# Which operand stays still: a down projection that accumulates rows instead of columns

## The chip, the cores and the metric

One Trainium2 chip, one of its cores. The metric is the device time of one execution in microseconds. Engines are named as the profile names them: PE (TensorE matmul), PEld (its weight loads), DVE (VectorE), ACT (ScalarE), POOL (GpSimd), SP (SyncE, which here only issues DMAs).

## What is computed

Two layers on `x` of 8 batches of 128 rows of 256 values: a long-convolution cross attention, a mixture of experts, a softmax cross attention, and a second mixture of experts, each added to `x` with a gate. The change touches the two expert stages (the second with 32 experts of 176 and a group-limited top 6):

```python
g = jnp.einsum('th,ehm->etm', xf, gate_w)
u = jnp.einsum('th,ehm->etm', xf, up_w)
eo = jnp.einsum('etm,emh->eth', jax.nn.silu(g) * u, down_w)
routed = jnp.einsum('te,eth->th', combine, eo)
shared = jax.nn.silu(xf @ sh_gate_w) * (xf @ sh_up_w) @ sh_down_w
...
x = x + jnp.tanh(g_ffn[1]) * _L1_ffn_ref(_layernorm(x, axis=-1), ...)
```

All experts are computed for all 1024 rows; the combine weight scales the hidden activations before the down projection, so that the down projection sums over experts too.

## The kernel before, in words

An expert stage runs over tiles `t` of 128 hidden units: 12 tiles in the first stage (4 of the shared expert, 8 routed), 47 in the second (3 and 44). The 1024 rows (`T`) stand in two halves of 512 (`HALF`), four batches each (`HB`); the 256 model values in two blocks of 128 (`KT`). float32 products are made of three products of float32r parts: high by high, high by low, low by high.

For each tile and half, `gate_up_half` (matmul on L954) keeps a 128 x 128 block of gate or up weights in the array and streams 512 columns of the transposed, normalised input; gate and up sums land in two PSUM banks. ACT takes silu of the gate (L397), DVE multiplies by the combine weight (L714) and by up (L716), ACT makes the high part `h_hi` (L402), DVE the low part `h_lo` (L721). `hidden_low` bears the semaphore `hlo_done`. Then `down_half` (matmul on L974) keeps 128 x 128 blocks of the down weights and streams the 512 columns of `h_hi` or `h_lo`; its result, transposed (model value by row), accumulates over all tiles of the stage in banks 4 to 7, one for each block and half.

PE's order is written out by hand: gate and up of tile t, then down of tile t - 1, in a hardware loop of two tiles. In the last tiles (L1053 to L1067) the halves are interleaved: gate half 0 of the last tile, down half 0 of the tile before, gate half 1, down half 0 of the last tile (`last`), down half 1 of the tile before, and down half 1 of the last.

Since the result is transposed, it is turned at the stage's end. After each last half ACT copies two banks to SBUF (`out_of_banks`, L407; it stands in ACT's queue between `silu` and `high` of the last tile), and PE transposes them by 128 x 128 blocks into banks 0 to 3 (`to_rows`, L1049), which raises `yT_ready`. `add_pair` (L601) on DVE adds one pair of batches from one bank to `X`; behind the first stage DVE goes on from there with the statistics and the norm of attention, behind the second SP sends each pair out (L299).

PSUM has eight banks. `XBANK` and `LOGITS` say where an expert stage puts the transposed input and the router's logits; banks 0 to 3 hold gate and up, 4 to 7 the output. Routing in the second stage ends in a store of the combine weights to DRAM and loads of them spread over the partitions (L257), for which the first routed tile waits; PE transposes the combine weights on L1029. Attention between the stages uses L1080, L1091, L1092, L1102 and L1115; L1091 is a bf16 matmul of 512 columns, L1102 float32 matmuls of 17.

Of the kernel before, what the change touches and what calls it, by code (L numbers as in the profile page):

```python
# [23 lines left out]
ACT = mybir.ActivationFunctionType  # L24
AX = mybir.AxisListType

P = 128
B, S, D = 8, 128, 256
T = B * S
KT = D // P  # L30
HALF = 512
NHALF = T // HALF
HB = HALF // S
# [21 lines left out]
GU = 2 * KT * P  # L55
# [3 lines left out]
def build(nc, a, out):  # L59
    with ExitStack() as ctx:  # L60
# [11 lines left out]
        ident = sb("ident", [P, P])  # L72
# [26 lines left out]
        def take(*shape):  # L99
# [4 lines left out]
            if len(shape) == 1:  # L104
# [16 lines left out]
        combT = take(T)  # L121
        yT = take(KT, T)
        xT = take(KT, T)
# [46 lines left out]
                 "comb_out", "whi_gu", "whi_d", "first_lo", "wlo_gu", "wlo_d", "gu_done", "down_done", "silu_done",  # L170
                 "sc_done", "h_done", "hhi_done", "hlo_done", "y_bank", "y_copied", "yT_ready", "x_full")
        L = [{name: sem(f"{name}{n}") for name in names} for n in range(2)]
# [19 lines left out]

        XBANK = [[[5, 6], [7, 4]], [[2, 3], [5, 6]]]
        LOGITS = [5, 4]

# [159 lines left out]
        def _(act):  # L355
# [30 lines left out]
            def experts(n, transposed):  # L386
# [8 lines left out]
                def silu(t, h):  # L395
                    act.wait_ge(q["gu_done"], turn(t, h))
                    act.activation(sg[:, h * HALF:(h + 1) * HALF], bank[2 * h], ACT.Silu).then_inc(q["silu_done"], 1)  # L397

                def high(t, k, h):
                    cols = slice(h * HALF, (h + 1) * HALF)  # L400
                    act.wait_ge(q["h_done"], turn(t, h))
                    act.copy(h_hi[k][:, cols], hh[:, cols]).then_inc(q["hhi_done"], 1)  # L402

                def out_of_banks(h):
                    for t in range(KT):
                        act.wait_ge(q["y_bank"], KT * h + t + 1)
                        act.copy(yT[:, t, h * HALF:(h + 1) * HALF], bank[4 + 2 * t + h]).then_inc(q["y_copied"], 1)  # L407

                def step(t, k, landed=None, last=False, split=True):
                    if not last and split:  # L410
                        split_gu(t + 1, 1 - k, landed)
                    act.wait_ge(q["down_done"], t - 1)
                    act.copy(w_hi[k][:, GU:], w_raw[:, k, GU:]).then_inc(q["whi_d"], 1)
                    if last:
                        silu(t, 0)
                        high(t, k, 0)
                        silu(t, 1)
                        out_of_banks(0)
                        high(t, k, 1)
                        out_of_banks(1)  # L420
                        return
                    for h in range(NHALF):
                        silu(t, h)
                    for h in range(NHALF):
                        high(t, k, h)
# [28 lines left out]
                for h in range(NHALF):  # L454
                    act.wait_ge(q["comb_T"], h + 1)
                    act.copy(combT[0:E, h * HALF:(h + 1) * HALF], bank[2 + h][0:E, :]).then_inc(q["comb_copied"], 1)
                for t in range(3, S0):
# [48 lines left out]
        def _(dve):  # L506
# [196 lines left out]
            def hidden(n, t, h, r=None):  # L703
                q, cols = L[n], slice(h * HALF, (h + 1) * HALF)
                dve.wait_ge(q["silu_done"], turn(t, h))
                if not isinstance(t, int) or t > 0:
                    dve.wait_ge(q["hlo_done"], turn_before(t, h))
                if r is None:
                    dve.tensor_tensor(hh[:, cols], sg[:, cols], bank[2 * h + 1], ALU.mult).then_inc(q["h_done"], 1)
                else:  # L710
                    index, slot, landed = r
                    if h == 0:
                        dve.wait_ge(c_in[n][slot], landed)
                    dve.tensor_tensor(hh[:, cols], sg[:, cols], cb[slot][:, cols], ALU.mult).then_inc(q["sc_done"], 1)  # L714
                    dve.wait_ge(q["sc_done"], 2 * index + (h + 1))
                    dve.tensor_tensor(hh[:, cols], hh[:, cols], bank[2 * h + 1], ALU.mult).then_inc(q["h_done"], 1)  # L716

# [112 lines left out]

            y0 = L[0]["yT_ready"]
            add_pair(0, y0, 2, 4)
# [50 lines left out]
            for q in range(B // 2):  # L883
                add_pair(q, L[1]["yT_ready"], 3, 8)


        @block.tensor
        def _(pe):
# [55 lines left out]
            def experts(n, norm, transposed):  # L944
                q, S0, N, E = L[n], SHARED[n], NT[n], EXPERTS[n]

                def gate_up_half(t, k, h):
                    x = slice(h * HALF, (h + 1) * HALF)
                    for g in range(2):
                        m = 0  # L950
                        for c in range(KT):
                            w = slice((g * KT + c) * P, (g * KT + c + 1) * P)
                            for wp, xp in ((w_hi[k], xT_hi), (w_hi[k], xT_lo), (w_lo[k], xT_hi)):
                                mm = pe.matmul(bank[2 * h + g], wp[:, w], xp[:, c, x], start=m == 0, stop=m == 3 * KT - 1)  # L954
                                m += 1
                    mm.then_inc(q["gu_done"], 1)
# [11 lines left out]
                def down_half(t, k, h, first=False, last=False):  # L968
                    pe.wait_ge(q["hlo_done"], turn(t, h))
                    x = slice(h * HALF, (h + 1) * HALF)  # L970
                    for c in range(KT):
                        w = slice(GU + c * P, GU + (c + 1) * P)
                        for m, (wp, hp) in enumerate(((w_hi[k], h_hi[k]), (w_hi[k], h_lo[k]), (w_lo[k], h_hi[k]))):
                            mm = pe.matmul(bank[4 + 2 * c + h], wp[:, w], hp[:, x], start=first and m == 0,  # L974
                                           stop=last and m == 2, skip_group_check=True)
                        if last:
                            mm.then_inc(q["y_bank"], 1)
                    return mm
# [47 lines left out]
                for h in range(NHALF):  # L1026
                    for b in range(h * HB, (h + 1) * HB):
                        c = (b - h * HB) * S
                        mm = pe.transpose(bank[2 + h][0:E, c:c + S], comb[:, b, 0:E], ident[:])  # L1029
                    mm.then_inc(q["comb_T"], 1)  # L1030
# [11 lines left out]

                def to_rows(h):
                    pe.wait_ge(q["y_copied"], KT * (h + 1))
                    for p in range(h * HB // 2, (h + 1) * HB // 2):
                        for b in (2 * p, 2 * p + 1):
                            for t in range(KT):
                                c = (b % 2) * D + t * P
                                mm = pe.transpose(bank[p][:, c:c + P], yT[:, t, b * S:(b + 1) * S], ident[:])  # L1049
                        mm.then_inc(q["yT_ready"], 1)  # L1050


                gate_up(N - 2, N % 2)  # L1053
# [10 lines left out]
                down_half(N - 2, N % 2, 1)  # L1064
                to_rows(0)
                down_half(N - 1, (N - 1) % 2, 1, last=True)
                to_rows(1)  # L1067

# [132 lines left out]
```

## Time and profile before

| | us |
|---|---|
| median of 3 runs | 704.9 (703.95 to 705.41) |
| profiled execution, first to last instruction | 701.0 |
| PE busy | 659.5 |
| DVE busy | 452.2 |
| ACT busy | 255.7 |

The profiled span runs from the first to the last instruction of one execution, and the time of a run contains a little more. Matmuls are pipelined: one is shown as busy until its modelled end, and the next starts before that, so the distance from start to start tells what one costs. The profile follows back from the last instruction what released each step; that is the chain. Weight loads are a row of their own (PEld) and overlap the matmuls.

### The profile page before, as it was taken

Reading aid. Unit: us, or ns where it says so; the run is one execution under the profiler, and the core shown is the slowest. Engines: PE = TensorE matmul, PEld = TensorE weight load, DVE = VectorE, ACT = ScalarE, POOL = GpSimd, SP = SyncE. Lnnn points to the kernel's source line nnn. Section 1 sums busy time; section 2 is a strip of 40 time slices with the busy share of each in tenths; the row PEclk is TensorE's granted clock in tenths of the full one; section 3 lists DMA queues with packets and bytes.
Section 4 is the critical chain, followed back from the end, with each engine's and each line's share of the span. In section 5 each row is a group of like instructions: output and inputs, shape, how many; then the busy total and the mean of one; then the engine's idle time right before and its main releaser. Section 6 shows DMA issues by size and latency. Waiting matters only on the chain.

```text
span 701.0 us, 9279 instructions
## 1 busy us (share of the span) xinstructions
PE 659.5 (94%) x2926; PEld 504.2 (72%) x2926; DVE 452.2 (65%) x859; ACT 255.7 (36%) x469; POOL 61.5 (9%) x42
## 2 busy tenths in 40 slices
PE   5999599999979999984999999999999999999997
PEld 2544487888737778763788888888888888888885
DVE  7799854656597787682565665566665556556664
ACT  1200253433335556531333333433433333333332
POOL 3579220000000002010000000000000000000000
PEclk9999899999999999997999999999999999999999
DMA  7210302332100001005455444444444444444431
GB/s 223 86 45 1 80 29 103 107 112 97 46 0 1 0 1 46 2 22 134 138 122 118 112 110 108 109 105 105 107 115 109 111 113 113 109 111 107 105 83 60
DMA packets 23859, 59.68 MB, mean 85 GB/s; under 512 B 2713, under 2 KB 8889, under 8 KB 23713
## 3 DMA queue, kind: packets, MB, share of 16 engines
q1 hardware_dynamic: 21777, 56.44, 32.0%
q10 hardware_dynamic: 2064, 3.01, 1.3%
q8 instruction: 10, 0.16, 0.1%
q14 instruction: 8, 0.07, 0.0%
HBM read 56.90 MB, written 2.55 MB: 85 GB/s over the span
## 4 chain that ended last, share of the span: by engine, by line
PE 80%; DVE 12%; issue 3%; DMA 3%; ACT 2%; DVEq 1%; ACTq 0%
PE psum L954 46%; PE psum L974 21%; PE psum L1102 4%; PE psum L1092 3%; DVE arena L577 3%; PE psum L1115 2%; DVE nt L538 1%; DMA arena<-comb_rows 1%; PE psum L894 1%; PE psum L1091 1%; DMA comb_rows<-arena 1%; DVE bnst L556 1%; DVE arena L815 1%; DVE arena L811 1%; DMA X<-in_x_dram 1%
## 5 line engine op out<-in xcount | busy, mean ns | idle before, releaser
L954 PE MATMUL psum<-xT_hi,w_hi 128*128 128x512 f32 x472 | 188.2, 399 | 13.8 <-DVE arena L716 8.9
L954 PE MATMUL psum<-xT_hi,w_lo 128*128 128x512 f32 x472 | 188.5, 399 | 0.0
L954 PE MATMUL psum<-xT_lo,w_hi 128*128 128x512 f32 x472 | 187.3, 397 | 0.0
L714 DVE TENSOR_TENSOR arena<-arena 128x512 f32<-128x512 f32 x104 | 72.0, 692 | 168.1 <-ACT arena L397 156.5
L397 ACT ACTIVATE arena<-psum 128x512 f32<-128x512 f32 x118 | 70.4, 598 | 229.2 <-PE psum L954 229.2
L954 PEld LDWEIGHTS psum<-xT_hi,w_hi 128*128 128x128 f32 x472 | 89.3, 189 | 36.8 <-issue 12.3
L954 PEld LDWEIGHTS psum<-xT_lo,w_hi 128*128 128x128 f32 x472 | 89.0, 189 | 21.8 <-issue 0.2
L954 PEld LDWEIGHTS psum<-xT_hi,w_lo 128*128 128x128 f32 x472 | 89.1, 189 | 21.2
L402 ACT CAST h_hi<-arena 128x512 fp32r<-128x512 f32 x118 | 72.9, 617 | 75.7 <-DVE arena L716 63.1
L974 PE MATMUL psum<-h_hi,w_hi 128*128 128x512 f32 x236 | 93.1, 394 | 0.0
L974 PE MATMUL psum<-h_lo,w_hi 128*128 128x512 f32 x236 | 93.0, 394 | 0.0
L974 PE MATMUL psum<-h_hi,w_lo 128*128 128x512 f32 x236 | 91.8, 389 | 0.0
L721 DVE TENSOR_TENSOR h_lo<-arena,h_hi 128x512 fp32r<-128x512 f32 x118 | 81.6, 692 | 10.8 <-ACT h_hi L402 6.2
L716 DVE TENSOR_TENSOR arena<-arena,psum 128x512 f32<-128x512 f32 x104 | 71.4, 687 | 3.5
L974 PEld LDWEIGHTS psum<-h_hi,w_hi 128*128 128x128 f32 x236 | 44.3, 188 | 11.0
L974 PEld LDWEIGHTS psum<-h_hi,w_lo 128*128 128x128 f32 x236 | 44.3, 188 | 10.2
L974 PEld LDWEIGHTS psum<-h_lo,w_hi 128*128 128x128 f32 x236 | 44.3, 188 | 9.7
L729 DVE TENSOR_TENSOR w_lo<-w_raw,w_hi 128x512 fp32r<-128x512 f32 x51 | 35.0, 686 | 15.8 <-ACT w_hi L393 15.8
L393 ACT CAST w_hi<-w_raw 128x512 fp32r<-128x512 f32 x55 | 33.9, 616 | 10.4 <-DMA w_raw<-in_w_dram 10.4
L339 POOL TENSOR_TENSOR w_lo<-w_raw,w_hi 128x512 fp32r<-128x512 f32 (+1 forms) x14 | 15.1, 1100 | 218.6 <-ACT w_hi L378 160.2
L1102 PEld LDWEIGHTS psum<-V,arena 128*128 128x128 f32 x256 | 31.2, 192 | 2.9 <-issue 1.6
L1102 PE MATMUL psum<-V,arena 128*128 128x17 f32 (+1 forms) x256 | 31.4, 255 | 1.3 <-ACT arena L481 1.1
(119 smaller groups left out, 598.7 us busy)
## 6 DMA issues: line engine op xcount, KB each, us to landing
arena<-comb_rows SPq DMA_DIRECT2D x52, 512.0 KB, 3.7
w_raw<-in_w_dram SPq DMA_DIRECT2D x57, 384.0 KB, 4.9
arena<-lag_rows_dram SPq DMA_DIRECT2D x16, 128.0 KB, 2.9
comb_rows<-arena SPq DMA_DIRECT2D x1, 1320.0 KB, 14.1
V<-in_ctx_v_dram ACTq DMA_DIRECT2D x1, 1088.0 KB, 7.1
X<-in_x_dram ACTq DMA_DIRECT2D x2, 512.0 KB, 4.1
arena<-in_ctx_T_rev_dram SPq DMA_DIRECT2D x2, 512.0 KB, 6.5
KBD<-in_ctx_T_dram SPq DMA_DIRECT2D x16, 64.0 KB, 2.7
```

The lines of the kernel that those rows point to most:

```text
L393: act.copy(w_hi[k][:, :GU], w_raw[:, k, :GU]).then_inc(q["whi_gu"], 1)
L397: act.activation(sg[:, h * HALF:(h + 1) * HALF], bank[2 * h], ACT.Silu).then_inc(q["silu_done"], 1)
L402: act.copy(h_hi[k][:, cols], hh[:, cols]).then_inc(q["hhi_done"], 1)
L577: dve.tensor_reduce(oA[:, :, bass.ds(h * A_HD, A_HD)], prod[k], AX.X, ALU.add).then_inc(conv_out, 1)
L714: dve.tensor_tensor(hh[:, cols], sg[:, cols], cb[slot][:, cols], ALU.mult).then_inc(q["sc_done"], 1)
L716: dve.tensor_tensor(hh[:, cols], hh[:, cols], bank[2 * h + 1], ALU.mult).then_inc(q["h_done"], 1)
L721: dve.tensor_tensor(h_lo[k][:, cols], hh[:, cols], h_hi[k][:, cols].bitcast(F32), ALU.subtract).then_inc(q["hlo_done"], 1)
L729: dve.tensor_tensor(w_lo[k][:, :GU], w_raw[:, k, :GU], w_hi[k][:, :GU].bitcast(F32), ALU.subtract).then_inc(q["wlo_gu"], 1)
L954: mm = pe.matmul(bank[2 * h + g], wp[:, w], xp[:, c, x], start=m == 0, stop=m == 3 * KT - 1)
L974: mm = pe.matmul(bank[4 + 2 * c + h], wp[:, w], hp[:, x], start=first and m == 0, stop=last and m == 2, skip_group_check=True)
L1092: pe.matmul(bank[j], qc[k][:, t, :], KBD[:, bass.ds(b, 1), t, h:h + HQ, :].rearrange("p o h s -> p (o h s)"), start=False, stop=True).then ...
L1102: mm = pe.matmul(out_bank(b)[:, c:c + C_HD + 1], PTs[j % 2][:, h, :], V[:, bass.ds(b, 1), head, :].rearrange("p o c -> p (o c)"), start=Tr ...
```

## The change

The down projection swaps its operands. For each batch of a half it keeps the 128 x 128 block of `h_hi` or `h_lo` in the array (128 hidden units by the batch's 128 rows) and streams the 256 columns of the tile's down weights. The sum comes out as rows by model values, in banks 0 to 3, two batches to a bank of 512 words: just the layout that `add_pair` reads. The copies `out_of_banks`, the transposes `to_rows` and their semaphores go; the last matmul of each pair of batches raises `y_ready`. Gate and up move to banks 4 to 7 (`GATE`), and the transposed input and the logits to banks 0 to 3. Since one bank now takes two sums side by side, only the first matmul of the even batch starts the bank.

```diff
-        yT = take(KT, T)
+        spare_words = take(KT, T)
...
-        XBANK = [[[5, 6], [7, 4]], [[2, 3], [5, 6]]]
-        LOGITS = [5, 4]
+        XBANK = [[[0, 1], [2, 3]], [[2, 3], [0, 1]]]
+        LOGITS = [0, 2]
+        GATE = 4
...
-                    act.activation(sg[:, h * HALF:(h + 1) * HALF], bank[2 * h], ACT.Silu).then_inc(q["silu_done"], 1)
+                    act.activation(sg[:, h * HALF:(h + 1) * HALF], bank[GATE + 2 * h], ACT.Silu).then_inc(q["silu_done"], 1)
...
-                def out_of_banks(h):
-                    for t in range(KT):
-                        act.wait_ge(q["y_bank"], KT * h + t + 1)
-                        act.copy(yT[:, t, h * HALF:(h + 1) * HALF], bank[4 + 2 * t + h]).then_inc(q["y_copied"], 1)
...
                         silu(t, 1)
-                        out_of_banks(0)
                         high(t, k, 1)
-                        out_of_banks(1)
...
-            y0 = L[0]["yT_ready"]
+            y0 = L[0]["y_ready"]
...
                 def down_half(t, k, h, first=False, last=False):
                     pe.wait_ge(q["hlo_done"], turn(t, h))
-                    x = slice(h * HALF, (h + 1) * HALF)
-                    for c in range(KT):
-                        w = slice(GU + c * P, GU + (c + 1) * P)
-                        for m, (wp, hp) in enumerate(((w_hi[k], h_hi[k]), (w_hi[k], h_lo[k]), (w_lo[k], h_hi[k]))):
-                            mm = pe.matmul(bank[4 + 2 * c + h], wp[:, w], hp[:, x], start=first and m == 0,
+                    for b in range(h * HB, (h + 1) * HB):
+                        rows, cols = slice(b * S, (b + 1) * S), slice((b % 2) * D, (b % 2 + 1) * D)
+                        for m, (hp, wp) in enumerate(((h_hi[k], w_hi[k]), (h_lo[k], w_hi[k]), (h_hi[k], w_lo[k]))):
+                            mm = pe.matmul(bank[b // 2][:, cols], hp[:, rows], wp[:, GU:], start=first and m == 0 and b % 2 == 0,
                                            stop=last and m == 2, skip_group_check=True)
-                        if last:
-                            mm.then_inc(q["y_bank"], 1)
+                        if last and b % 2 == 1:
+                            mm.then_inc(q["y_ready"], 1)
...
-                def to_rows(h):
-                    pe.wait_ge(q["y_copied"], KT * (h + 1))
-                    for p in range(h * HB // 2, (h + 1) * HB // 2):
-                        for b in (2 * p, 2 * p + 1):
-                            for t in range(KT):
-                                c = (b % 2) * D + t * P
-                                mm = pe.transpose(bank[p][:, c:c + P], yT[:, t, b * S:(b + 1) * S], ident[:])
-                        mm.then_inc(q["yT_ready"], 1)
...
                 down_half(N - 1, (N - 1) % 2, 0, last=True)
                 down_half(N - 2, N % 2, 1)
-                to_rows(0)
                 down_half(N - 1, (N - 1) % 2, 1, last=True)
-                to_rows(1)
```

The other lines of the diff put `GATE +` before the bank number wherever a gate, up or transposed combine bank is read or written.

## Rows read from the trace of the kernel before

**Rows 1.** The page: PE's busy time; the chain's shares by line.
```profile
PE 659.5 (94%) x2926; PEld 504.2 (72%) x2926; DVE 452.2 (65%) x859; ACT 255.7 (36%) x469; POOL 61.5 (9%) x42
...
PE psum L954 46%; PE psum L974 21%; PE psum L1102 4%; PE psum L1092 3%; DVE arena L577 3%; PE psum L1115 2%; DVE nt L538 1%; DMA arena<-comb_rows 1%; PE psum L894 1%; PE psum L1091 1%; DMA comb_rows<-arena 1%; DVE bnst L556 1%; DVE arena L815 1%; DVE arena L811 1%; DMA X<-in_x_dram 1%
```

**Rows 2.** The chain in order of time, second stage: start, length (us), what.
```profile
337.11 2.76 PE psum L974 x12
...
339.87 5.61 PE psum L954 x24
345.48 2.76 PE psum L974 x12
```

**Rows 3.** Stretches: length, busy us of PE, PEld, DVE, ACT, POOL; granted clock, DMA.
```profile
191.00:195.00 4.00, 2.93 (x15) 1.43 (x13) 3.51 (x18) 1.16 (x3) 0.00 (x0) 1.00 0.00 0
330.00:333.00 3.00, 3.00 (x8) 2.33 (x8) 1.99 (x4) 0.68 (x2) 0.00 (x0) 0.50 0.65 190
340.00:680.00 340.00, 340.00 (x1463) 274.30 (x1462) 202.59 (x325) 127.72 (x243) 0.00 (x0) 1.00 0.48 111
```

**Rows 4.** PE's waits: line, released by, us in total, times, longest.
```profile
PE psum L954 <- DVE arena L716: 8.9, 1, 8.9
...
PE psum L1029 <- DVE arena L709: 0.7, 1, 0.7
```

**Rows 5.** The chain in order of time, first stage, its downs and its end.
```profile
99.40 2.76 PE psum L974 x12
...
182.17 1.39 PE psum L974 x6
...
189.82 0.67 DVE X L601
```

**Rows 6.** End of the second stage: one row of the chain, then single instructions.
```profile
686.20 1.39 PE psum L974 x6
...
691.12 1.28 ACT L407 COPY arena<-psum 128x512 f32<-128x512 f32 x2
...
691.78 0.69 DVE L716 TENSOR_TENSOR arena<-arena,psum 128x512 f32<-128x512 f32 x1
...
693.15 0.69 DVE L721 TENSOR_TENSOR h_lo<-arena,h_hi 128x512 fp32r<-128x512 f32 x1 [0.69 <-ACT h_hi L402]
...
695.17 0.40 PE L974 MATMUL psum<-h_hi,w_lo 128*128 128x512 f32 x1
...
696.93 1.41 DVE L601 SCALAR_TENSOR_TENSOR X<-psum,tgates,X 128x512 f32<-128x512 f32 x2 [1.77 <-PE psum L1049]
```

**Rows 7.** Single down matmuls and one load: start, shown duration (us), engine.
```profile
420.89 0.40 PE L974 MATMUL psum<-h_hi,w_hi 128*128 128x512 f32 x1
420.89 0.19 PEld L974 LDWEIGHTS psum<-h_lo,w_hi 128*128 128x128 f32 x1
421.12 0.40 PE L974 MATMUL psum<-h_lo,w_hi 128*128 128x512 f32 x1
...
421.36 0.39 PE L974 MATMUL psum<-h_hi,w_lo 128*128 128x512 f32 x1
...
421.58 0.39 PE L974 MATMUL psum<-h_hi,w_hi 128*128 128x512 f32 x1
```

**Rows 8.** Attention: eight loads for tiny matmuls; a bf16 matmul and its successor.
```profile
230.36 0.97 PEld L1102 LDWEIGHTS psum<-V,arena 128*128 128x128 f32 x8
...
231.28 0.38 PE L1091 MATMUL psum<-cmask,ident_bf 128*128 128x512 bf16 x1
...
231.50 1.02 PE L1092 MATMUL psum<-KBD,arena 128*128 x2
```

**Rows 9.** First and last of five L954 matmuls behind the long wait.
```profile
330.12 0.63 PE L954 MATMUL psum<-xT_lo,w_hi 128*128 128x512 f32 x1
...
331.82 0.63 PE L954 MATMUL psum<-xT_hi,w_lo 128*128 128x512 f32 x1
```

More of the change, by code:

```diff
@@ L170, in build @@
                  "comb_out", "whi_gu", "whi_d", "first_lo", "wlo_gu", "wlo_d", "gu_done", "down_done", "silu_done",
-                 "sc_done", "h_done", "hhi_done", "hlo_done", "y_bank", "y_copied", "yT_ready", "x_full")
+                 "sc_done", "h_done", "hhi_done", "hlo_done", "y_ready", "x_full")
         L = [{name: sem(f"{name}{n}") for name in names} for n in range(2)]
@@ L455, in experts @@
                     act.wait_ge(q["comb_T"], h + 1)
-                    act.copy(combT[0:E, h * HALF:(h + 1) * HALF], bank[2 + h][0:E, :]).then_inc(q["comb_copied"], 1)
+                    act.copy(combT[0:E, h * HALF:(h + 1) * HALF], bank[GATE + 2 + h][0:E, :]).then_inc(q["comb_copied"], 1)
                 for t in range(3, S0):
@@ L708, in hidden @@
                 if r is None:
-                    dve.tensor_tensor(hh[:, cols], sg[:, cols], bank[2 * h + 1], ALU.mult).then_inc(q["h_done"], 1)
+                    dve.tensor_tensor(hh[:, cols], sg[:, cols], bank[GATE + 2 * h + 1], ALU.mult).then_inc(q["h_done"], 1)
                 else:
@@ L715, in hidden @@
                     dve.wait_ge(q["sc_done"], 2 * index + (h + 1))
-                    dve.tensor_tensor(hh[:, cols], hh[:, cols], bank[2 * h + 1], ALU.mult).then_inc(q["h_done"], 1)
+                    dve.tensor_tensor(hh[:, cols], hh[:, cols], bank[GATE + 2 * h + 1], ALU.mult).then_inc(q["h_done"], 1)
             def hidden_low(n, t, k, h):
@@ L883, in _ @@
             for q in range(B // 2):
-                add_pair(q, L[1]["yT_ready"], 3, 8)
+                add_pair(q, L[1]["y_ready"], 3, 8)
         @block.tensor
@@ L953, in gate_up_half @@
                             for wp, xp in ((w_hi[k], xT_hi), (w_hi[k], xT_lo), (w_lo[k], xT_hi)):
-                                mm = pe.matmul(bank[2 * h + g], wp[:, w], xp[:, c, x], start=m == 0, stop=m == 3 * KT - 1)
+                                mm = pe.matmul(bank[GATE + 2 * h + g], wp[:, w], xp[:, c, x], start=m == 0, stop=m == 3 * KT - 1)
                                 m += 1
@@ L1028, in experts @@
                         c = (b - h * HB) * S
-                        mm = pe.transpose(bank[2 + h][0:E, c:c + S], comb[:, b, 0:E], ident[:])
+                        mm = pe.transpose(bank[GATE + 2 + h][0:E, c:c + S], comb[:, b, 0:E], ident[:])
                     mm.then_inc(q["comb_T"], 1)
```

## The prediction

> **What bounds the kernel now.** I read the page's busy times and chain first, then the chain in order of time, then stretches, PE's waits, and last single instructions. PE is busy for 94% of the span, and 67% of the chain is the matmuls of the two expert stages, L954 (gate and up) and L974 (down) [rows 1]. In time order a steady tile is 5.61 us of L954 and 2.76 us of L974 with nothing between them [rows 2]; from 340 to 680 us PE is busy without a gap at the full clock, while DVE is busy for 60% and ACT for 38% of that stretch [rows 3]. So the kernel is set, for most of its time, by how closely PE's matmuls follow each other. The one long wait in the expert stages, 8.9 us, stands at the start of the second, where the combine weights make a round trip through DRAM [rows 4]. At the ends of the stages the chain leaves PE: behind the first it is ACT and DVE [rows 5], behind the second the copies, transposes and last residual adds [rows 6].
>
> **What the change does to one tile's down projection.** Before: twelve matmuls of 512 columns, each with a load of 128 stationary columns. After: eight batches times three products, 24 matmuls of 256 columns and 24 loads. The streamed columns stay 6144; the loads double. So the edit is worth what one matmul of 256 full-rate columns with its own load costs, start to start. I call that the spacing c. Before, the spacing is 2.76 us / 12 = 230 ns [rows 2]; c breaks even at 115 ns, and each ns above that costs 24 ns per tile. No row shows a matmul of 256 such columns, so I bound c from its neighbours.
>
> The shown durations overlap (0.40 us for a matmul that is followed after 0.23 [rows 7]), so I go by starts. Each load starts with the matmul before its own and shows 0.19 us, less than the 0.23 to the next start [rows 7]: at 512 columns it is hidden, with room left. *The load's floor:* where the matmuls are tiny (17 columns, L1102), eight loads take 0.97 us, the last of them 0.19; (0.97 - 0.19) / 7 = 111 ns from load to load [rows 8]. *The stream's floor:* while the granted clock is at the lower of its two levels (1.2 GHz, 0.50 [rows 3]), five starts of L954 lie 4 x 0.425 us apart [rows 9]. At 2.4 GHz the same 512 columns would take 213 ns, and 256 of them 107. So c is at least 111 ns.
>
> The rest is how the 17 ns by which L974's spacing at full clock (230) exceeds these 213 carry over to 256 columns. If they belong to the stream, they halve and c is 115. If they belong to the pair of load and matmul, they stay, and c is 107 + 17 = 124; with L954's excess (5.61 us / 24 = 234, so 21 ns) it is 128. I take the second, on the line that is changed: c = 124. The reason is in the starts: matmuls of the same 512 columns on the same line follow each other after 0.22, 0.23 or 0.24 us [rows 7], so the excess depends on which operands meet, and a plain limit of the stream would give one figure. Two things leave room on both sides. A bf16 matmul of 512 columns (L1091) is followed after 0.22 us with the load of a float32 matmul in the same time [rows 8], so a load alone costs a stream at most a few ns; the excess is that of 4-byte columns at full rate. And in the new form a load of 111 ns fills nearly the whole of each stream of 107, where today it fills half.
>
> Per tile: 24 x 124 = 2.98 us against 2.76, **+0.216 us**.
>
> **How many tiles are on the path.** First stage, 12 tiles: the chain holds L974 from tile 0 (99.40) to half of tile 10 (182.17, six matmuls) [rows 5]; then ACT and DVE lead, and PE's remaining down halves end before DVE asks for them. 10.5 tiles. Second stage, 47 tiles: tiles 0 and 1 lie ahead of the 0.7 us that PE waits at L1029, which cover their 0.43 us, and tile 2 ahead of the 8.9 us wait [rows 4]; were both covers gone, these tiles would add 0.65 us. Tiles 3 (337.11 [rows 2]) to 44 and half of tile 45 (686.20 [rows 6]) are on the path, 42.5. Together 53 x 0.216 = **+11.4 us**.
>
> **The end of the second stage.** Today PE's last down matmul starts at 695.17; then come ACT's copies and PE's transposes, and DVE's last two adds run from 696.93 to 698.34, 0.70 each, after a wait of 1.77 us for the transposes [rows 6]. The changed kernel needs neither copy nor transpose. In the same times (without the shift of the tiles before): the chain behind the last gate matmul (silu, two products, h_hi, h_lo) ends at 693.84 as today [rows 6]. PE's two down halves ahead of it begin near 690.4 (686.20 + 1.39 and a gate half of 2.8) and end near 693.4, so their own excess is hidden by that chain. The last half runs from 693.9 to about 695.6 with its drain. DVE does adds 0 and 1 from 693.84 until 695.2; add 2 follows, as its bank is complete in mid-half, and add 3 ends near 696.6 in place of 698.34: **-1.8 us**, and the output transfer behind it moves along. Bounds: -1.3 (a last half at 138 ns and one more delay of a semaphore) and -2.1 us. ACT's copies ahead of h_hi cost nothing today: they end at 692.40, and DVE's product, which h_hi needs, at 692.47 [rows 6].
>
> **The end of the first stage** gains nothing: its chain goes from h_lo straight into add 0, at 189.82, and on through the statistics and the norm [rows 5]; the other adds stand behind these in DVE's order, and their banks were ready before. PE's 16 transposes and ACT's four copies there were covered already, and the waits y_bank and y_copied that go free nobody on the path.
>
> **Bank numbers** (gate and up to 4 to 7, output, transposes and logits to 0 to 3): each new pair of writer and reader keeps a wait that is there today: the first down behind the logits' reader, attention's scores behind the adds, gate banks 4 and 5 behind the copies of the last attention transposes, which PE already awaits ahead of its last values. Nothing on SP's or POOL's queue moves. I cost it at 0, between -0.5 and +0.7 us (the size of the short wait in [rows 4]).
>
> **Sum.** +11.4 - 1.8 = +9.6 us on the profiled span of 701.0. The runs' median, 704.9, lies 3.9 us above that span, and I take this as constant: 704.9 + 9.6 = **714.5 us**. In general: 704.9 - 1.8, and 53 x 24 ns = 1.27 us for every ns of c above 115.
>
> **Rivals.** *Not slower: the excess belongs to the stream.* Then c = 115, the tiles cost nothing, and the 1.8 us of the end remain: 703.1 us. At the load's floor of 111 ns it would be 53 x 0.096 = 5.1 us less, 698.0. It decides below c = 116.4, where 53 tiles cost 1.8 us. For it: the bf16 row, and that load and stream both fit in 115; against it: the unequal starts. Chance 0.24. The Trainium skill (TensorE: Matmul & The Clock Gate, Back-to-back issue gap) gives N/2.4 + 2.5 ns for the isolated gap, 109 ns for 256 columns, by which the sum would be an estimated 695.7; its figure for 512 columns, 216 ns, agrees with the bf16 row's 0.22 us, but not with the 230 ns of L974.
>
> *Slower by more: load and stream share one rate.* 512 + 128 columns in 230 ns is 0.359 ns a column; 256 + 128 take 138 ns, so +0.55 us per tile, 53 x 0.55 = 29.3, less 1.8: 732.4 us. For it: the excess is there only when both run at full rate; against it: a shared rate would have cost the bf16 row as much. Chance 0.17.
>
> *Load and matmul in series.* c = 107 + 111 = 218 ns, 53 x 2.47 = 131 us, 834 us. Against it: each load starts with the matmul before its own [rows 7]. Chance 0.03. The Trainium skill (TensorE: Matmul & The Clock Gate, Part 3, The mechanism) says that a load overlaps matmuls in flight only where their row groups differ, and ours use all rows; the trace shows the overlap all the same, so the trace decides.
>
> *The clock falls.* PE's pause behind the first stage grows by the transposes that leave (about 1 us). The granted clock is full there, at 191 to 195 us; the 0.50 of 330 to 333 us stands behind the 8.9 us wait [rows 3, 4]. A drop would add 1 to 3 us, about 716.5. Chance 0.03.
>
> **How the numbers follow.** The forecast (c from 116 to 131 ns, 705 to 725 us) has 0.53. The range of 700 to 733 reaches from just above the load's floor to the shared rate; about 0.07 lies below and 0.1 above. About 0.2% (1.4 us) is what a measurement of this kernel can tell from no change; that is c from 115.3 to 117.5. Of the first rival 0.17 is faster and 0.07 the same, and 0.01 of the same comes from the forecast's lower edge; the rest, 0.75, is slower.
>
> **What would show it.** In the changed profile: the 24 down matmuls of a tile as one piece of the chain, 2.98 us long (2.76 or less: the first rival; 3.3: the second; 5.2: the third); a steady tile every 8.6 us; PE still without gaps from 340 us on; the last add ending within 1.5 us of the last matmul's start; the first stage's end as long as before. The forecast is wrong if c is not within 116 to 131 ns, or if a wait appears in the steady stretch.

## The result, and the profile of the changed kernel

| | before | changed |
|---|---|---|
| median of 4 runs, us | 704.42 (703.23 to 705.41) | 708.27 (707.6 to 708.5) |
| profiled execution, first to last instruction, us | 701.0 | 706.6 |

The ratio is 1.0054, with an interval of 1.004 to 1.0068: 3.9 us slower. A second measurement, beside other runs of the kernel before, gave 1.0067 (1.0052 to 1.0082), 4.8 us. The sign was forecast, and the time lies within the range of 700 to 733, but the forecast of +9.6 us was more than twice what came.

The page, busy times of the engines and the chain by line (L948 is now gate and up, L967 down):

```profile
PE 663.8 (94%) x3594; PEld 539.5 (76%) x3602; DVE 452.2 (64%) x859; ACT 251.1 (36%) x461; POOL 61.3 (9%) x42
...
PE psum L948 45%; PE psum L967 22%; PE psum L1073 3%; PE psum L1083 3%; PE psum L909 1%; PE psum L913 1%; PE psum L910 1%; PE psum L1096 1%; DVE nt L532 1%; DVE arena L809 1%; DVE arena L805 1%; DMA arena<-comb_rows 1%; PE psum L888 1%; DVE arena L571 1%; DVE X L595 1%
```

Beside [rows 1]: the same two lines carry 67% of the chain, PE is still busy for 94%, and about 670 matmuls and loads more stand in the trace. The bound is what it was.

The chain of the changed kernel in order of time (start, length in us, what):

```profile
99.97 2.88 PE psum L967 x24
...
183.68 1.44 PE psum L967 x12
...
191.36 0.67 DVE X L595
...
197.42 1.86 PE psum L1073 x2
...
331.42 8.56 PE psum L948 x24
...
339.98 2.87 PE psum L967 x24
342.85 5.59 PE psum L948 x24
348.44 2.88 PE psum L967 x24
...
692.77 1.44 PE psum L967 x12
...
700.46 1.98 DVE X L595 x3
```

A tile's 24 down matmuls are one piece of 2.88 us, so c = 2.88 / 24 = 120 ns; the twelve of before took 2.76 [rows 2]. Gate and up take 5.59 in place of 5.61, so a steady tile costs 0.09 to 0.10 us more (348.44 - 339.98 = 8.46, against 8.37 in [rows 2]). Single instructions show the same spacing (start, shown duration, engine):

```profile
424.48 0.19 PEld L967 LDWEIGHTS psum<-w_hi,h_lo 128*128 128x128 f32 x1
424.59 0.28 PE L967 MATMUL psum<-w_hi,h_lo 128*128 128x256 f32 x1
424.71 0.28 PE L967 MATMUL psum<-w_lo,h_hi 128*128 128x256 f32 x1
424.83 0.28 PE L967 MATMUL psum<-w_hi,h_hi 128*128 128x256 f32 x1
```

The starts lie 0.12 apart. A load's shown 0.19 us is now longer than the distance between two starts, where it was shorter in [rows 7], and PE's list of waits names none for it: shown durations of loads overlap each other too.

Nor is there a new wait in the steady stretch (stretch: length, busy us of PE, PEld, DVE, ACT, POOL; granted clock, DMA share):

```profile
340.00:680.00 340.00, 340.00 (x1933) 296.71 (x1933) 200.48 (x321) 127.54 (x242) 0.00 (x0) 1.00 0.49 111
```

Beside [rows 3], PE is without a gap and at the full clock in both. From the chains of both kernels [rows 2, 5, 6] the span splits into five stretches:

| stretch of the chain | before | changed | difference, us |
|---|---|---|---|
| start to tile 0's down | 99.40 | 99.97 | +0.57 |
| from there to the first stage's add 0 | 90.42 | 91.39 | +0.97 |
| from there to tile 3's down, second stage | 147.29 | 148.62 | +1.33 |
| from there to the last steady down half | 349.09 | 352.79 | +3.70 |
| from there to the end | 14.80 | 13.83 | -0.97 |
| sum | 701.0 | 706.6 | +5.6 |

The second and the fourth line are the down projection: 4.67 us for the 53 tiles, 0.088 each. The profiled execution of before was a quick one of its kernel. In every run for which both are known the time lies 1.8 us (1.7 to 1.9) above the span, so this one took about 702.8; that is why the profiles differ by 5.6 us and the medians by less. The first line, ahead of every down, does not follow the change: a gate half there starts at 91.73, 91.92 and 93.57 in the three profiles with the old first stage and nothing filled ahead of it, and anywhere from 91.78 to 93.85 in the seven with the new one. Of the third line, 0.8 us is lost behind the first stage (below), and 1.0 at the gate and up behind the wait for the combine weights, 8.56 us at 331.42 against 7.56: from 333 to 337 us the granted clock is 0.50 in the changed kernel and 0.96 before. The routing and its transfers between the two give 0.5 back. The 1.0 is no steady price: in the six profiles with both stages changed and that wait not filled, this gate and up take from 7.05 to 8.50 us (8.40 in the one shown, from start to start).

### The profile page after: what moved, and what is told of

It is laid out like the page before. It is cut to its first block, busy times and chain, and to the rows that moved or that the text cites. A ratio compares the mean times of both kernels' runs of the same rounds, so it can differ in the third digit from the quotient of the medians.

```text
span 706.6 us, 10615 instructions
## 1 busy us (share of the span) xinstructions
PE 663.8 (94%) x3594; PEld 539.5 (76%) x3602; DVE 452.2 (64%) x859; ACT 251.1 (36%) x461; POOL 61.3 (9%) x42
## 4 chain that ended last, share of the span: by engine, by line
PE 81%; DVE 12%; DMA 2%; issue 2%; ACT 2%; DVEq 0%; ACTq 0%
PE psum L948 45%; PE psum L967 22%; PE psum L1073 3%; PE psum L1083 3%; PE psum L909 1%; PE psum L913 1%; PE psum L910 1%; PE psum L1096 1%; DVE nt L532 1%; DVE arena L809 1%; DVE arena L805 1%; DMA arena<-comb_rows 1%; PE psum L888 1%; DVE arena L571 1%; DVE X L595 1%
## 5 line engine op out<-in xcount | busy, mean ns | idle before, releaser
L948 PE MATMUL psum<-xT_hi,w_hi 128*128 128x512 f32 x472 | 190.4, 403 | 13.0 <-DVE arena L710 8.3
L948 PE MATMUL psum<-xT_hi,w_lo 128*128 128x512 f32 x472 | 187.0, 396 | 0.0
L948 PE MATMUL psum<-xT_lo,w_hi 128*128 128x512 f32 x472 | 186.2, 395 | 0.0
L967 PE MATMUL psum<-w_hi,h_hi 128*128 128x256 f32 x472 | 133.7, 283 | 1.3 <-DVE h_lo L715 1.3
L967 PE MATMUL psum<-w_lo,h_hi 128*128 128x256 f32 x472 | 133.6, 283 | 0.0
L967 PE MATMUL psum<-w_hi,h_lo 128*128 128x256 f32 x472 | 133.4, 283 | 0.0
L948 PEld LDWEIGHTS psum<-xT_hi,w_hi 128*128 128x128 f32 x472 | 89.5, 190 | 32.2 <-issue 10.7
L948 PEld LDWEIGHTS psum<-xT_hi,w_lo 128*128 128x128 f32 x472 | 89.3, 189 | 22.6
L948 PEld LDWEIGHTS psum<-xT_lo,w_hi 128*128 128x128 f32 x472 | 89.6, 190 | 18.6 <-issue 0.2
L967 PEld LDWEIGHTS psum<-w_hi,h_hi 128*128 128x128 f32 x472 | 90.3, 191 | 4.3 <-DVE h_lo L715 1.7
L967 PEld LDWEIGHTS psum<-w_hi,h_lo 128*128 128x128 f32 x472 | 90.3, 191 | 2.6
L967 PEld LDWEIGHTS psum<-w_lo,h_hi 128*128 128x128 f32 x472 | 90.3, 191 | 0.0
L715 DVE TENSOR_TENSOR h_lo<-arena,h_hi 128x512 fp32r<-128x512 f32 x118 | 81.6, 692 | 10.7 <-ACT h_hi L403 6.2
L1073 PE MATMUL psum<-KBD,arena 128*128 128x512 f32 (+1 forms) x64 | 34.2, 616 | 0.5
```

The lines of the kernel that those rows point to most:

```text
L715: dve.tensor_tensor(h_lo[k][:, cols], hh[:, cols], h_hi[k][:, cols].bitcast(F32), ALU.subtract).then_inc(q["hlo_done"], 1)
L948: mm = pe.matmul(bank[GATE + 2 * h + g], wp[:, w], xp[:, c, x], start=m == 0, stop=m == 3 * KT - 1)
L967: mm = pe.matmul(bank[b // 2][:, cols], hp[:, rows], wp[:, GU:], start=first and m == 0 and b % 2 == 0, stop=last and m == 2, skip_group_c ...
L1073: pe.matmul(bank[j], qc[k][:, t, :], KBD[:, bass.ds(b, 1), t, h:h + HQ, :].rearrange("p o h s -> p (o h s)"), start=False, stop=True).then ...
```

## The experiments

**What a load and a matmul cost at other sizes.** Behind the last down matmul of the changed kernel stand eight series of 24 matmuls whose results nothing reads, each with its own load; lines L1134 to L1148 in this order, with 512, 384, 256, 128 columns behind loads of 128 columns, then 512 and 256 behind loads of 64, and 256 and 128 behind loads of 32.

```diff
             experts(1, 2, 2)
 
+            def held(i, cols):
+                return h_hi[0][:, (i % B) * S:(i % B) * S + cols]
+
+            R = range(24)
+            w512, w384, w256, w128 = (w_hi[0][:, 0:c] for c in (512, 384, 256, 128))
+            for i in R:
+                pe.matmul(bank[4][:, 0:512], held(i, 128), w512, start=i == 0, stop=i == 23)
...
+            for i in R:
+                pe.matmul(bank[7][0:32, 0:128], held(i, 32), w128, start=i == 0, stop=i == 23)
```

> The changed kernel with eight series of 24 float32r matmuls added behind its last down matmul, which write banks that nobody reads any more; so the time is longer by these series and only their spacings are read. Series: 512, 384, 256 and 128 streamed columns with a load of 128 stationary columns, then 512 and 256 with a load of 64, then 256 and 128 with a load of 32. My theory of the forecast (the excess over 107 or 213 ns belongs to the pair of load and matmul): spacings near 228, 175, 120 and 111 or less in the first four, and the excess shrinks with the load, 512 columns with a load of 64 falling to 215 to 222 ns. Rival stream (the excess belongs to the streamed columns): spacings in proportion to the columns, 512 columns still 230 with a load of 64, 256 still 115 to 120 with a load of 32. Rival load floor (a load beside a full-rate stream takes 120 ns): 256 and 128 columns both give 120 with a load of 128, and 256 columns fall to 107 to 110 ns with a load of 64 or 32.

The chain of that kernel in order of time:

```profile
702.42 5.47 PE psum L1134 x24
707.89 4.18 PE psum L1136 x24
712.08 2.87 PE psum L1138 x24
714.94 2.63 PE psum L1140 x24
717.58 5.52 PE psum L1142 x24
723.10 2.75 PE psum L1144 x24
725.85 2.72 PE psum L1146 x24
728.57 1.44 PE psum L1148 x24
```

By 24: 228, 174, 120 and 110 ns at 512, 384, 256 and 128 columns with full loads; 230 and 115 with loads of 64; 113 and 60 with loads of 32. A second kernel of the same kind, with the same edit in other sizes, filled the gaps: 512 with a load of 128, 512 with one of 32, then 320 and 192 with 128, 64 with 32, and 256 with the same block of 128 loaded again each time.

> As the first series of spacings, behind the changed kernel: 24 float32r matmuls each of 512 columns with a load of 128, 512 with a load of 32, 320 and 192 with a load of 128, 64 with a load of 32, and 256 with a load of 128 that is the same block every time. The first series gave 228, 174, 120 and 110 ns for 512, 384, 256 and 128 columns with a load of 128, and 113 and 60 for 256 and 128 with a load of 32. If the pair of load and matmul has a fixed excess of 13 to 15 ns down to the load's floor: 320 columns take 147 ns, 192 columns 111. If the load is the cause of the excess, 512 columns with a load of 32 take 220 ns (213 and the 7 that 256 and 128 showed); if the stream is, 228 as with 128. 64 columns with a load of 32 take 33 ns, or more if the load of 32 has a floor above that.

```profile
702.11 5.47 PE psum L1134 x24
707.58 5.56 PE psum L1136 x24
713.14 3.51 PE psum L1138 x24
716.65 2.66 PE psum L1140 x24
719.32 0.77 PE psum L1142 x24
720.09 2.96 PE psum L1144 x24
```

That is 228, 232, 146, 111, 32 and 123 ns. Against streams at 213/512 = 0.416 ns a column (the prediction's figure from [rows 9]), the excess with full loads is 15, 14, 13 and 13 ns at 512, 384, 320 and 256 columns. It hardly shrinks with the columns, as the reading of the pair has it. At 192 and 128 columns the spacing stops falling, at 110 to 111 ns, which is the load's floor that [rows 8] gave; a floor of 120 is out. Of the lengths tried, 256 columns is the shortest whose spacing lies above that floor.

The other half of the first expectation failed. At 512 columns the excess does not shrink with the load: 215 to 222 ns were expected with a load of 64, and the series took 230, and 232 with a load of 32. With loads of 64 the excess is 17 ns at 512 columns and 8 at 256, in proportion to the columns, as the rival stream has it; with loads of 32 it is 19 at 512 and 5 to 7 at 64 to 256. So neither reading holds alone: at 512 columns 15 to 19 ns are there whatever the load, at 256 columns 7 to 8 are, and there a full load adds 5 to 7 more. What makes either part is not settled; 256 columns behind the same block each time took 123 in place of 120, so which operand is loaded plays a small part too. The Trainium skill (TensorE: Matmul & The Clock Gate, Back-to-back issue gap) gives N/2.4 + 2.5 ns for the isolated gap, an estimated 109, 56 and 29 ns for 256, 128 and 64 columns; the series with loads of 32 come near it (113, 60, 32), those with full loads do not.

**Only cut, not swapped.** The kernel before, with each down matmul of 512 columns cut into two of 256 with a load each; the weights stay stationary, and copies and transposes remain.

```diff
-                            mm = pe.matmul(bank[4 + 2 * c + h], wp[:, w], hp[:, x], start=first and m == 0,
-                                           stop=last and m == 2, skip_group_check=True)
+                            for part in range(2):
+                                xs = slice(h * HALF + part * D, h * HALF + (part + 1) * D)
+                                mm = pe.matmul(bank[4 + 2 * c + h][:, part * D:(part + 1) * D], wp[:, w], hp[:, xs],
+                                               start=first and m == 0 and part == 0, stop=last and m == 2, skip_group_check=True)
```

> The kernel before, each down matmul of 512 columns cut into two of 256 with a load of the same down weights each; the copies and transposes at the ends stay. If the number of loads alone makes the down projection dearer: the 24 matmuls of a tile take 2.88 us as in the changed kernel, the steady tile 8.46 us against 8.37, and the run is 53 x 0.09 to 0.12 us = 5 to 6 us slower than before, about 1 us more than the changed kernel, since it keeps the old end. If the swapped operands themselves are the cause (other tiles streamed and held), the spacing differs from 120 ns: at 115 ns the run is the same as before.

707.74 us against 703.65, ratio 1.0052 (1.0034 to 1.0069). A steady tile of its chain:

```profile
406.24 2.88 PE psum L976 x24
409.12 5.59 PE psum L954 x24
```

The same 2.88, and the same 5.59 for gate and up, whose code is untouched. The run is 4.1 us slower than before, a little less than the 5 to 6 expected, and no slower than the changed kernel (1.0054 and 1.0067), though its old end should have cost it about 1 us more; that difference is within what the medians can tell. So which operand stays still has no price in the steady tiles; the count of loads and the shorter streams have it.

**One stage at a time.** The change in the first stage alone, and in the second alone; the diff is the same for both, but `ROWS` is `[False, True]` in the second.

```diff
-        GATE = 4
+        ROWS = [True, False]
...
+        GATE = [4 if r else 0 for r in ROWS]
...
+                    if not ROWS[n]:
+                        x = slice(h * HALF, (h + 1) * HALF)
+                        for c in range(KT):
...
```

> The change in the first expert stage alone; the second stage as before. By the count of tiles on the path, 10.5 x 0.09 us = 1 us slower than before, and up to 1 us more if the clock falls in the pause behind that stage; no gain at its end. If the first stage's end had gained too, the run would be the same as before or faster.

> The change in the second expert stage alone. By the count 42.5 x 0.09 us = 3.8 us from the tiles, less 1 to 1.8 us at the end: 2 to 3 us slower than before. If what the whole change cost came from the pause behind the first stage (the granted clock there), this run is within 1 us of before.

First stage alone: 705.66 against 703.65, 1.0024 (1.0014 to 1.0034), +2.0 us. Second alone: 706.54, 1.0037 (1.0024 to 1.005), +2.9 us. Both are as expected. Together they make 4.9, the whole by the second measurement (4.8). From the profiles, 10.5 tiles at 0.09 give 1.0 us of the first; the other microsecond is not the down projection's. The stretch behind the first stage shows a candidate, first in the kernel with the first stage changed, then in the other (columns as above):

```profile
195.00:210.00 15.00, 10.11 (x30) 4.46 (x31) 13.18 (x39) 5.02 (x8) 0.00 (x0) 0.89 0.00 1
```

```profile
195.00:210.00 15.00, 10.46 (x43) 5.17 (x42) 13.58 (x39) 5.35 (x9) 0.00 (x0) 1.00 0.00 0
```

The granted clock is 0.89 in one and full in the other.

**The clock behind the first stage.** In the changed kernel the clock falls at the same place; in one stretch of 4 us its mean is 0.57:

```profile
197.00:201.00 4.00, 3.95 (x7) 1.49 (x8) 2.34 (x5) 1.90 (x3) 0.00 (x0) 0.57 0.00 0
```

There the pair of attention matmuls at 197.42 takes 1.86 us. What went ahead of the fall is in PE's instructions behind the first stage (start, duration, and in brackets how long PE was idle before it and for whom it waited), changed kernel, then the kernel before:

```profile
195.97 0.44 PE L1061 MATMUL psum<-ident,arena 128*128 128x128 f32 x2 [1.99 <-DVE arena L800]
```

```profile
192.21 1.09 PE L1049 MATMUL psum<-ident,arena 128*128 128x128 f32 x8 [0.68 <-ACT arena L407]
...
194.42 0.44 PE L1080 MATMUL psum<-ident,arena 128*128 128x128 f32 x2 [0.26 <-DVE arena L806]
```

Before, the transposes (L1049) split PE's idle time behind the last down half into 0.68 and 0.26 us, 0.94 together. Without them it is one pause of 1.99 us, 1.05 more, as one of the rivals had it. The fall (0.89 over 15 us) stands in all six profiles that have the new first stage with this pause, and in none of the kernel before, the cut matmuls or the new second stage alone. To test it, the helper that already runs one matmul of 512 columns there, whose result nothing reads, runs three:

```diff
             busy = KBD[:, 0, 0, 0:HQ, :].rearrange("p h s -> p (h s)")
-            keep_clock(1, 7, busy)
+            keep_clock(3, 7, busy)
```

> The changed kernel with two more of the 512-column matmuls that already stand ahead of attention (0.86 us each, read by nobody), which fill PE's 2.0 us pause behind the first stage. If that pause is what lowers the clock for 3.4 us at 197 us, the clock stays full at 195 to 210 us, the two products of L1073 there take 0.86 us and not 1.86, and the run is 0.7 to 1.5 us shorter than after_again. If the drop comes from elsewhere (less work in attention itself), the time is that of after_again.

The changed kernel was run once more beside it, as the comparison:

> The changed kernel once more, beside the next three on one chip: 1.004 to 1.006 of before, 3 to 4 us slower, and the granted clock falls again at about 197 us in the profile if that comes from the pause that the removed transposes leave behind the first stage. If it was chance, the clock stays full there.

With the pause filled (chain, then stretch):

```profile
196.88 1.04 PE psum L1073 x2
```

```profile
195.00:210.00 15.00, 10.40 (x41) 5.48 (x42) 13.69 (x37) 6.12 (x10) 0.00 (x0) 1.00 0.00 1
```

The clock stays full and the pair takes 1.04 us. From attention's first norm to the second stage's first gate matmul it is 85.99 us, against 86.81 and 86.77 in the two profiles of the changed kernel and 86.03 before, so the cause of this step is shown. Its price is 0.8 us there, and over the six profiles with the fall 0.3 to 0.8 (86.31 to 86.81). With the first stage alone changed it is 0.3, so the rest of that run's other microsecond stays open. The expected gain is not in the median: 708.15 us (705.56 to 709.3), beside 708.2 for the changed kernel (707.5 to 708.88). Two of its runs, 705.56 and 705.71, had a mean clock of 0.987 and 0.986; the other four, 707.72 to 709.3, one of 0.980 to 0.981. The profile is of the run of 705.71, so where the clock was lower in those four is not shown.

**The end of the kernel.** Counted from the start of the last gate and up matmul (696.60 us, and 689.99 before), DVE's last adds end after 6.50 us, where it was 8.35: 1.85 earlier, the 1.8 of the prediction. The span's end comes only 0.99 earlier, 10.03 against 11.02. So 0.86 us is lost behind the adds. The last adds and the issue of the output transfers, changed kernel, and then its transfers from 700 to 707 us (issues: KB each, median us to landing):

```profile
700.38 2.72 DVE L595 SCALAR_TENSOR_TENSOR X<-psum,tgates,X 128x512 f32<-128x512 f32 x4
...
701.15 2.83 SPq L300 DMA_DIRECT2D out_dram<-X  x4
```

```profile
q8 instruction: 1, 0.02, 1.0%
...
out_dram<-X SPq DMA_DIRECT2D x4, 256.0 KB, 2.8
```

Before, a landing took 2.2 us. Two explanations: SP issues four transfers so closely that its own queue holds them up (its second issue takes 1.13 us here), or the fetch of instructions on the queue q8, which falls among the transfers, slows them. In the next kernel ACT issues the second and fourth transfer:

```diff
-            for q in range(B // 2):
+            for q in range(0, B // 2, 2):
                 sp.wait_ge(x_new, 8 + q + 1)
...
+            for q in range(1, B // 2, 2):
+                act.wait_ge(x_new, 8 + q + 1)
+                act.dma_start(out[2 * q:2 * q + 2].rearrange("b s d -> s b d"), X[:, 2 * q:2 * q + 2, :]).then_inc(out_done, 16)
```

> The changed kernel with output transfers 1 and 3 issued from ACT's queue and 0 and 2 from SP's. The forecast put the end at -1.8 us and the trace gave -1.0: the last add ends 1.85 us earlier, but the last transfer lands 3.1 us after it, in place of 2.3. If the crowding of the four issues on SP is the cause, the last landing comes 0.4 to 0.8 us earlier and the stretch from the last add to the end is 2.3 to 2.7 us; if the four transfers share the DMA engines, the landings stay where they are.

707.92 us, no different from the 708.2 of the changed kernel. In its profile the end comes 9.65 us after that matmul's start, 0.4 earlier, and the stretch from the last add to the end is 3.15 us (3.5 in the changed kernel), not the 2.3 to 2.7 that crowding would have given; the landings still take 2.7 to 2.8, with the fetch again among them. In the profiles of the filled pause and of the second stage alone the fetch comes earlier, landings take 2.4, and the end lies at 9.43 and 9.46. The filled pause, same two views:

```profile
698.95 2.35 SPq L300 DMA_DIRECT2D out_dram<-X  x4
```

```profile
out_dram<-X SPq DMA_DIRECT2D x4, 256.0 KB, 2.4
```

So four issues just as close, all from SP, also land in 2.4, and crowding on SP does not make the 2.8. Five profiles of the row-wise end with the fetch among the transfers (landings of 2.7 to 3.0, those of the two kernels with series included) and three without (the third, below, lands in 2.4 and ends at 9.50) agree with the second explanation; no run moved the fetch alone, so it is not shown.

**Fillings in the kernel before.** If clock falls cost this kernel time, filling its pauses should pay before any change. Here `keep_clock` ahead of the first stage runs 14 matmuls in place of 6, and behind tile 2's down in the second stage nine matmuls add zero to the output banks while PE waits for the combine weights.

```diff
...
+                if n == 1:
+                    for i in range(9):
+                        pe.matmul(bank[4 + i % 4], nought[:], busy, start=False, stop=False, skip_group_check=True)
...
-            keep_clock(6, 7, spare)
+            keep_clock(14, 7, spare)
```

> The kernel before, with PE's two long waits filled: eight more matmuls that nobody reads ahead of the first stage's norm, and nine matmuls with a stationary block of zeros, which add zero to the output banks, ahead of the first routed tile of the second stage. If PE's pauses are what halves the granted clock at 74 to 81 us and 323 to 333 us, it stays full there; the transposes and the first matmuls behind the norm take about 1.5 us less, the first gate and up behind the wait 5.6 us and not 7.56, and the run is 3 to 4 us (0.5%) faster than before. If the clock falls for another reason, the run is the same as before or, where the added work is in the way, slower.

703.82 us, ratio 1.0003 (0.9987 to 1.0018): nothing of the 3 to 4 us expected, with the clock full from 330 to 333 us, where it was 0.50 [rows 3]. That stretch, and then the chain, which says where the gain went:

```profile
330.00:333.00 3.00, 3.00 (x15) 2.40 (x14) 1.12 (x2) 1.11 (x3) 0.00 (x0) 1.00 0.54 175
```

```profile
321.45 14.15 DMA comb_rows<-arena
...
336.29 7.81 DMA w_raw<-in_w_dram
...
347.44 5.83 PE psum L956 x24
```

In the kernel before, the gate matmuls of tile 6 start at 348.24 (345.48 + 2.76 in [rows 2]), and here at 347.44, after PE has waited: the chain in front of them runs through the second store of the combine weights and then a load of weights, which stands behind that store's wait in SP's queue. Before, the slow clock had hidden this transfer. In the profile of the filled pause, too, the chain in front of tile 6 runs through this store (14.00 us) and the weights behind it (7.80). So one more edit issues the weights of the first two routed tiles ahead of that wait, in the kernel before with the fillings, and in the changed kernel with the same fillings and the filled pause:

```diff
-                for k in range(2):
-                    routed(0, k)
+                if n == 0:
+                    for k in range(2):
+                        routed(0, k)
+                else:
+                    for k in range(2):
+                        weights(SHARED[n] + k, (SHARED[n] + k) % 2)
+                        if k == 0:
+                            store(2, EXPERTS[1], comb_rest)
+                        sp.wait_ge(q["sc_done"], 2 * (k + 1))
+                    sp.wait_ge(comb_rest, 16)
+                    for k in range(2):
+                        combine(2 + k, k)
```

> The kernel before with both of PE's long waits filled, and SP's queue reordered at the start of the second stage: the weights of the second routed tile are asked for before SP waits for the long store of the combine weights. Filling alone gave no gain, since the chain then ran through that store (14 us) and the weights queued behind it (landing after 7.8 us, at 344 us). If that queue holds the time, the fifth gate and up starts 1 to 2 us earlier, and the run is 3 to 4 us (0.5%) faster than before. If the transfers themselves are too slow, nothing changes.

> The changed kernel with the same two fillings, the filled pause behind the first stage and the same order on SP, so that neither the clock nor that queue blurs the change. Against before_fill_order the change costs, by the tiles on the path, 53 x 0.10 to 0.12 us = 5.3 to 6.4 us, less 1.0 to 1.6 us at the end: 3.7 to 5.4 us slower than that run, so within 2 us of before.

Old operands: 700.03 us against 703.37, ratio 0.9959 (0.9945 to 0.9974), faster than both kernels of this case. New operands: 704.06, 1.0011 (0.9998 to 1.0024). The chains, old and then new:

```profile
328.72 5.85 PE psum L966 x24
334.57 2.75 PE psum L986 x12
337.31 5.61 PE psum L966 x24
```

```profile
330.62 5.84 PE psum L960 x24
336.46 2.88 PE psum L979 x24
339.34 5.59 PE psum L960 x24
```

Neither waits for weights here, and the gate and up behind the wait take 5.85 and 5.84 us. Both runs are as expected. The difference of this pair, 4.03 us, is the price of the change with the clock falls at these places gone. In the profiles it is +0.98 us from the first stage's first down to its last gate and up matmul (86.72 to 87.70), +3.97 from the gate behind the wait to the second stage's last gate and up matmul (358.51 to 362.48), and -1.47 from there to the end (10.97 to 9.50). These sum to 3.5. The runs with the highest mean clock (0.998), four with the new operands (702.73 to 704.06 us) and three with the old (699.95 to 700.03), lie 3.6 apart in the median; so the rest of the 4.03 is most likely the clock, which in the one profile of the new operands falls at 274.8 us, where it does in no other.

## Why the prediction was right and wrong, step by step

**The bound, and the tiles on the path: right.** PE's spacing sets the time, PE stays without gaps in the steady stretch, and the excess appears in both stages in the ratio of 10.5 to 42.5 tiles (0.97 and 3.70 us).

**The spacing: right in sign, mis-sized.** The step that failed is "c is 107 + 17 = 124". Of the two readings, the one taken gives the better price: the excess nearly stays when the columns halve. But the 17 ns of the down line of before was not the excess at 256 columns; it measured 13, so c is 120 and a down costs 0.12 us more, not 0.216. And it is not one excess of the pair that stays: with small loads it halves with the columns, as the other reading has it, and a full load brings 5 to 7 ns back at 256. The reason given, unequal starts at 512 columns, was not tested, so the right sign is in part luck. Gate and up, which the prediction left alone, lost 0.02 us of their 5.61 where short downs lie between them, in the changed kernel and in the one with cut matmuls. The 11.4 us of the sum measured 4.7. The sum's own lever, 1.27 us for each ns of c, makes 5.1 of the missing 6.7 from 4 ns of error, and the 0.02 us of gate and up, over 53 tiles, another 1.1; the 0.5 left is what 0.01 us in a tile makes over 53. With the break-even at 115 ns and the answer at 120, a neighbour's excess could give the sign but not half the size.

**The rivals.** At 120 ns the stream's own excess alone (115), a shared rate (138) and series (218) are all out. The clock behind the first stage, which had a chance of 0.03, fell, beside the forecast and not in its place, at 0.3 to 0.8 us where 1 to 3 were named. The row at 191 to 195 us, with its full clock, spoke of the pause as it was, not as it would be.

**The end of the second stage.** The adds end 1.85 us earlier, as worked out. What failed is the clause "and the output transfer behind it moves along": 0.86 us went to slower landings in this profile. In those without the fetch among the transfers the gain was 1.5 to 1.6.

**The end of the first stage, and the bank numbers: right but for the clock.** From the end of the last gate half to the start of attention's norm it is 7.57 us in both. PE's list has one new wait, of 0.6 us for h_lo ahead of the last down half of each stage (L967 on L715), where the transposes waited 0.7 for ACT's copies; behind the first stage the chain does not run through it. What did come of that end is the clock, above.

**The offset: wrong.** The 3.9 us between median and profiled span was read as constant. It is 1.8 in every execution; the other 2.1 was that the profiled execution was quicker than the median. Since a median was predicted from a median, this cost the forecast nothing, but the two kernels' profiles differ by more than their medians do. With before's own runs spread over 701.7 to 706.3, the change is known to about a microsecond only.

## What to carry to other kernels

Count loads, not only columns: with full 128-column loads, streams of 256 columns cost 120 ns each and of 512 columns 228 to 230, so keeping the operand still that allows the longer stream saved 4% of a down projection here, and the transposes that it needs at the end cost less than that over 53 tiles. Where an excess of a few ns per instruction is multiplied by over a thousand, take the instruction's price from a series of its own size before trusting a neighbour's. And a pause that is removed or a slow clock that is mended pays only up to the next release on the chain: look for the transfer behind it, as with the weights in SP's queue.

## What the runs showed of the hardware

- Load and float32r matmul of 128 stationary columns: 228, 174, 146, 120, 111 and 110 ns for 512, 384, 320, 256, 192 and 128 columns. A smaller load helps at 256 columns (115 with 64, 113 with 32) and not at 512 (230 and 232).
- The granted clock fell (0.57 in the mean of 4 us) after one pause of PE of 2.0 us behind the first stage. It stayed full where eight transposes split the idle time into 0.7 and 0.3 us, and where two more matmuls of 512 columns filled it. Matmuls of zeros into open sums held the clock through the wait in the second stage: 1.00 in place of 0.50.
- A fetch of instructions (0.02 MB) among four transfers of 256 KB goes with landings of 2.7 to 3.0 us in place of 2.4; that the one makes the other is not shown.
- Executions of one kernel differ by 4 to 5 us (701.67 to 706.26 us in the kernel before, 705.56 to 709.3 with the filled pause); the quickest of each had the highest mean granted clock (0.986 and 0.987).
